# One stored copy of the key parts, its transposes spread out, and a new order of the row scale, the weight scale and GpSimd's work

### What does this kernel compute?

```python
x = x + depool(_layernorm(x), ctx, lens, W_in, ...)
h = layernorm(_layernorm(x), ln1_g, ln1_b)
h = gelu(bitlinear(h, w1, b1))                # act_quant per row, weight_quant per matrix
x = x + bitlinear(layernorm(h, ln2_g, ln2_b), w2, b2)
q = _layernorm(x)
x = x + softmax(q @ K.T / sqrt(32) + b - 1e30 * masked) @ V   # 8 heads of 32
x = x + bit_linear(silu(depthwise_conv1d(bit_linear(_layernorm(x), w1))), w2)

def act_quant_fake(x):
    scale = 127.0 / clip(max(abs(x), axis=-1), 1e-05)
    return clip(round(x * scale), -128.0, 127.0) / scale
def weight_quant_fake(w):
    scale = 1.0 / clip(mean(abs(w)), 1e-05)
    return clip(round(w * scale), -1.0, 1.0) / scale
```

### What does the change do?

The key parts are kept once, in the order low, high, middle; a transpose now turns 64 columns into half of the PSUM partitions, and does so twice where a part was stored twice before. So a group of key tiles takes 16 transposes instead of 8, and three copies of whole key parts (two on GpSimd, one on ScalarE) are gone. Of the six groups, three are turned before q1 and three after the up product; group 1 is copied by VectorE, group 2 by ScalarE between the gelus, the last three by ScalarE after the second hidden tile was turned. VectorE's `weight_scale(1)` goes from ahead of the row scale to behind `q1` and `weight_clip(0)`, `weight_clip(1)` between the first two hidden tiles, and `weight_clip(3)` into the attention loop. GpSimd's `weight_round(1)`, `Klow` and mask wait until `w16` has the first clip; the mask takes the negated bias in one multiply and add.

```diff
@@ tiles
-        KPa, KPb = shared(LIVE_TAIL, HEADS * P, dt=BF16), shared(LIVE_TAIL, HEADS // 2 * P, dt=BF16)
+        KP = shared(LIVE_TAIL, HEADS * 3 * DH, dt=BF16).rearrange("p t (h s d) -> p t h s d", h=HEADS, s=3)
-        Khigh, Khigh2, Kmiddle, Kmiddle2 = (KPa[:, :, :].rearrange("p t (h s d) -> p t h s d", h=HEADS, s=4)[:, :, :, i, :] for i in range(4))
-        Klow, Khigh3 = (KPb[:, :, :].rearrange("p t (h s d) -> p t h s d", h=HEADS, s=2)[:, :, :, i, :] for i in range(2))
+        Klow, Khigh, Kmiddle = (KP[:, :, :, i, :] for i in range(3))
-        K_BANKS = (3, 4, 2)
+        K_BANKS = (3, 4, 2, 0, 1, 7)
...
@@ gpsimd
-            pool.wait_ge(sem["Kh"], 1)
-            g.tensor_copy(Khigh2, Khigh).then_inc(sem["Kcopy"], 1)
+            pool.wait_ge(ld["ld_battn"], 16)
+            g.tensor_scalar(nbattn[:, :], battn[:, 0:1], -1.0, 0.0, ALU.mult, ALU.add).then_inc(sem["g_step"], 1)
             rsqrt(5, rc1[:, :], r1[:, :])
-            g.tensor_copy(Khigh3, Khigh).then_inc(sem["Kcopy"], 1)
...
+            pool.wait_ge(sem["w16"], 1)
             weight_round(1)
-
             pool.wait_ge(sem["Km"], 2)
             g.tensor_tensor(Klow, heads(Krest[:, :, :]), Kmiddle, ALU.subtract).then_inc(sem["Kl"], 1)
+            pool.wait_ge(ld["ld_mrow"], 16)
+            g.tensor_scalar(masktail[:, :], mtail_i[:, :], -1.0, -MASK_STEP, ALU.add, ALU.mult).then_inc(sem["g_step"], 1)
+            pool.wait_ge(sem["g_step"], 2)
+            g.tensor_scalar(masktail[:, :], masktail[:, :], 1.0, nbattn[:, 0:1], ALU.mult, ALU.add).then_inc(sem["maskneg"], 1)
 
             pool.wait_ge(ld["ld_rowf"], 48)
             for t in range(NT):
                 n = N_OF[t]
                 pool.wait_ge(sem["X1"], t + 1)
                 g.tensor_tensor(X1b[0:n, t, :], X1[0:n, t, :], b2[0:n, :], ALU.add).then_inc(sem["X1b"], 1)
-
-            pool.wait_ge(ld["ld_mrow"], 16)
-            pool.wait_ge(ld["ld_battn"], 16)
-            g.tensor_scalar(masktail[:, :], mtail_i[:, :], -1.0, -MASK_STEP, ALU.add, ALU.mult).then_inc(sem["g_step"], 1)
-            pool.wait_ge(sem["g_step"], 1)
-            g.tensor_scalar(masktail[:, :], masktail[:, :], battn[:, 0:1], None, ALU.subtract).then_inc(sem["maskneg"], 1)
...
@@ scalar
-            for part in (Kmiddle, Kmiddle2):
-                A.activation(part, heads(Krest[:, :, :]), ACT.Copy).then_inc(sem["Km"], 1)
+            A.activation(Kmiddle, heads(Krest[:, :, :]), ACT.Copy).then_inc(sem["Km"], 1)
...
             weight_abs(1)
-            for g in range(LIVE_TAIL):
-                keys_turned(g)
-
+            keys_turned(0)
...
             centered(0)
-            keys_turned(LIVE_TAIL)
+            keys_turned(2)
             gelu(2)
...
             centered(1)
-            keys_turned(LIVE_TAIL + 1)
             centered(2)
...
             turned2(1)
+            for g in range(3, KGROUPS):
+                keys_turned(g)
             queries_turned(0)
@@ vector
-            weight_scale(1)
             settled()
             step(quant_scale(sc1[:, :], am1[:, :]))
...
             weight_clip(0)
-            weight_clip(1)
-
+
+            dve.wait_ge(sem["K_ps"], 2)
+            V_.tensor_copy(*turned_keys(1)).then_inc(sem["Kab_v"], 1)
+            weight_scale(1)
...
             hidden(0)
+            weight_clip(1)
             hidden(1)
...
-                           (8, lambda: weight_clip(2)), (11, lambda: queries(HALO)), (12, halo_queries)]
+                           (8, lambda: weight_clip(2)), (14, lambda: weight_clip(3)), (11, lambda: queries(HALO)), (12, halo_queries)]
...
                 last_tiles()
-                if nkt == LIVE_TAIL:
-                    weight_clip(3)
@@ tensor
             def keys_turned(g):
                 if g >= 3:
-                    pe.wait_ge(sem["Kab"], g - 2)
-                o = bank16(K_BANKS[g % 3])
+
+                    pe.wait_ge(sem["hp"], {3: 1, 4: 2, 5: 5}[g])
+                o = bank16(K_BANKS[g])
                 if g < LIVE_TAIL:
-                    pe.wait_ge(sem["Km"], 3)
-                    pe.wait_ge(sem["Kcopy"], 1)
+
+                    pe.wait_ge(sem["Km"], 2)
                     for h in range(HEADS):
-                        last = TR(o[:, h * P:(h + 1) * P], KPa[:, g, h * P:(h + 1) * P], ident16[:, :])
+                        for i in range(2):
+                            last = TR(o[half(i), h * P:(h + 1) * P], KP[:, g, h, 1:3, :].rearrange("p s d -> p (s d)"), ident16[:, :])
...
-            for g in range(LIVE_TAIL):
-                if g == len(K_BANKS):
-                    pe.wait_ge(sem["flag"], 1)
-                    weight_sum(1)
+            for g in range(3):
                 keys_turned(g)
...
+            pe.wait_ge(sem["flag"], 1)
+            weight_sum(1)
             pe.wait_ge(sem["w16"], 1)
-            pe.wait_ge(sem["wrec"], 2)
             for t in range(NT):
                 n = N_OF[t]
                 pe.wait_ge(sem["q1T"], (1, 2, 3)[t])
                 if t == 0:
                     pe.wait_ge(sem["X1"], NT)
+                    pe.wait_ge(sem["wrec"], 2)
                 elif t == HALO:
-                    pe.wait_ge(sem["Kab"], LIVE_TAIL)
+                    pe.wait_ge(sem["Kab"], 1)
...
-            for g in range(LIVE_TAIL, KGROUPS):
+            for g in range(3, KGROUPS):
                 keys_turned(g)
...
             down(0)
             turned2(1)
+            down(1)
             weight_sum(2, 2)
-            down(1)
+            pe.wait_ge(sem["Kab_v"], 1)
             query_parts(0)
+            pe.wait_ge(sem["Kab"], KGROUPS - 1)
```

More of the change, by code:

```diff
@@ L133, in build @@
         b1, ln2_g, ln2_b = (row_h[:, i, :] for i in range(3))
-        battn = sb("battn", 1)
+        battn, nbattn = sb("battn", 1), sb("nbattn", 1)
         convw, convb = sb("convw", HK, 3), sb("convb", HK)
@@ L262, in build @@
                          "out_ps X1 XB X1b q1 q1T_ps q1T dq1 up_ps hp gl nmean gvar r2 w2h sc2 t2 q2 q2T_ps q2T "
-                         "down_ps X2 wabs wsum_ps wrec wround wround_last w16 idx mcol mcol_ps flag maskneg Kh Km Kl Kcopy K_ps Kab zq Qm Ql Q_ps QA QB QT_ps QT halo_q QH "
+                         "down_ps X2 wabs wsum_ps wrec wround wround_last w16 idx mcol mcol_ps flag maskneg Kh Km Kl K_ps Kab Kab_v zq Qm Ql Q_ps QA QB QT_ps QT halo_q QH "
                          "s_ps Sc Ex ET_ps ET pv_ps att attT attT_ps halo_ps X3 q4 q4T_ps q4T dq4 undo_ps undo h_ps hh cv0 cv1 tap cv2_even cv2_odd sl row_ps "
@@ L275, in build @@
         UNDO_BANK, Q4_BANK = (2, 1, 0), (4, 5, 3)
-        WSUM_BANK = (0, 0, 7)
+        WSUM_BANK = (0, 0, 6)
         psD = (bank(2)[:, 0:D], bank(3)[:, 0:D], bank(2)[:, 0:D])
@@ L305, in by_mask, with turned_keys @@
                 part(KT, 0)
+        def turned_keys(g):
+            b = bank16(K_BANKS[g])
+            if g < LIVE_TAIL:
+                return KA[:, :, g * P:(g + 1) * P], b.rearrange("p (h n) -> p h n", h=HEADS)
+            two = slice((g - LIVE_TAIL) * 2 * P, (g - LIVE_TAIL + 1) * 2 * P)
+            return KB[:, :, two], b.rearrange("p (h n) -> p h n", h=HEADS // 2)
         def load_weight(eng, i):
@@ L431, in rest @@
                     g.tensor_scalar(maskneg[:, head], mrest_i[:, :], -1.0, -MASK_STEP, ALU.add, ALU.mult).then_inc(sem["g_step"], 1)
-                    pool.wait_ge(sem["g_step"], 2)
-                    g.tensor_scalar(maskneg[:, head], maskneg[:, head], battn[:, 0:1], None, ALU.subtract).then_inc(sem["rest_mask"], 1)
+                    pool.wait_ge(sem["g_step"], 3)
+                    g.tensor_scalar(maskneg[:, head], maskneg[:, head], 1.0, nbattn[:, 0:1], ALU.mult, ALU.add).then_inc(sem["rest_mask"], 1)
             def to_the_end(nkt, kt0):
@@ L516, in keys_turned @@
                 act.wait_ge(sem["K_ps"], g + 1)
[L517 to L522, removed]
+                o, i = turned_keys(g)
                 A.activation(o, i, ACT.Copy).then_inc(sem["Kab"], 1)
             weight_abs(1)
-            for g in range(LIVE_TAIL):
-                keys_turned(g)
+            keys_turned(0)
             q1T_bank = (5, 6, 7)
@@ L897, in query_parts @@
                     dve.wait_ge(sem["Q_ps"], 2 * t)
-                step(V_.tensor_copy(QPa[:, :, 0::2, :], z.unsqueeze(2).broadcast_to([P, HEADS, 2, DH])))
+                step(V_.tensor_copy(QPa[:, :, 0:2, :], z.unsqueeze(2).broadcast_to([P, HEADS, 2, DH])))
                 settled()
@@ L901, in query_parts @@
                 settled()
-                V_.tensor_copy(QPa[:, :, 1::2, :], qrest[:, :, :].unsqueeze(2).broadcast_to([P, HEADS, 2, DH])).then_inc(sem["Qm"], 1)
+                V_.tensor_copy(QPa[:, :, 2:4, :], qrest[:, :, :].unsqueeze(2).broadcast_to([P, HEADS, 2, DH])).then_inc(sem["Qm"], 1)
                 step(V_.tensor_copy(QPb[:, :, 0, :], z))
                 dve.wait_ge(sem["Qm"], t + 1)
-                V_.tensor_tensor(QPb[:, :, 1, :], qrest[:, :, :], QPa[:, :, 1, :], ALU.subtract).then_inc(sem["Ql"], 1)
```

(30 more changed lines are left out.)

### Where does the old version spend its time?

The page is one execution under the profiler, slowest core; times in us unless marked ns, Lnnn a source line. Parts: engine busy times, 40 slices in busy tenths (PEclk is TensorE's granted clock), DMA queues, the critical chain, the costliest instruction groups (busy, mean ns, idle before and its releaser), DMA issues.

```text
span 155.5 us, 1781 instructions; the slowest of 8 cores (153.5 to 155.5 us)
## 1 busy us (share of the span) xinstructions
PE 96.7 (62%) x538; PEld 58.3 (37%) x538; DVE 102.5 (66%) x268; ACT 79.5 (51%) x142; POOL 46.3 (30%) x65
## 2 busy tenths in 40 slices
PE   0139389732129600666799999999999157634570
PEld 0126155232012300453156667564655144222540
DVE  0765606994999988558797454764372696989620
ACT  0006177499536999952247666454645113661910
POOL 5007722150996015984360000101000103650000
PEclk9999857995555765555558999999999955555559
DMA  4787529999880000000000000000000000000011
GB/s 96 186 167 151 149 57 338 286 230 309 265 272 25 0 0 0 0 0 2 0 0 4 0 2 0 4 0 0 0 0 4 0 0 0 0 2 0 0 42 42
DMA packets 7711, 10.25 MB, mean 66 GB/s; under 512 B 1408, under 2 KB 6272, under 8 KB 7696
## 3 DMA queue, kind: packets, MB, share of 16 engines
q1 hardware_dynamic: 5792, 8.54, 20.5%
q10 hardware_dynamic: 1712, 0.94, 2.6%
q0 software_dynamic: 192, 0.59, 1.1%
HBM read 9.81 MB, written 0.26 MB: 65 GB/s over the span
## 4 chain that ended last, share of the span: by engine, by line
PE 44%; DVE 28%; issue 11%; POOL 9%; ACT 3%; DMA 2%; DVEq 0%; PEldq 0%; POOLq 0%; ACTq 0%
PE banks L1400 11%; PE banks L1381 7%; PE banks L1363 4%; PE banks L1365 4%; PE banks L1196 3%; PE banks L1211 3%; POOL rc L360 2%; DVE arena L812 2%; DVE arena L827 2%; PE banks L1461 2%; DVE arena L1095 2%; POOL arena L408 2%; DMA lens_i<-in_lens 2%; DVE arena L1087 2%; ACT arena L641 2%
## 5 line engine op out<-in xcount | busy, mean ns | idle before, releaser
L1068 DVE CUSTOM_DVE_ANT_0 arena<-banks,masktail 128x512 f32<-128x512 f32 (+1 forms) x17 | 11.7, 686 | 12.7 <-PE banks L1365 12.2
L1400 PE MATMUL banks<-arena,V 128*32 128x128 f32 x128 | 17.8, 285 | 0.0
L605 ACT ACTIVATE arena<-banks 128x512 f32<-128x512 f32 (+1 forms) x17 | 9.7, 571 | 14.7 <-PE banks L1381 14.7
L360 POOL TENSOR_TENSOR rc<-r,halfpow 128x1 f32<-128x1 f32 (+3 forms) x6 | 5.3, 886 | 37.2 <-DVE r L1036 16.6
L596 ACT ACTIVATE arena<-arena,mn 128x512 f32<-128x512 f32 (+1 forms) x17 | 12.2, 717 | 7.1 <-DVE mn L1068 7.1
L1400 PEld LDWEIGHTS banks<-arena,V 128*32 128x32 f32 x128 | 13.1, 113 | 3.2 <-issue 3.0
L1381 PE MATMUL banks<-ident,arena 128*128 128x128 f32 (+1 forms) x68 | 11.8, 299 | 0.3 <-PE banks L1396 0.3
L1381 PEld LDWEIGHTS banks<-ident,arena 128*128 128x128 f32 (+1 forms) x68 | 7.6, 149 | 5.4 <-ACT arena L596 3.9
L1363 PE MATMUL banks<-KA,QA 128*128 128x512 bf16 x16 | 7.3, 456 | 1.8 <-issue 0.8
L1272 PE MATMUL banks<-ident,q 128*128 128x128 bf16 (+1 forms) x24 | 2.4, 260 | 9.4 <-DVE q L866 9.4
L379 POOL TENSOR_SCALAR staged<-staged,wrec 128x2048 f32<-128x2048 f32 x3 | 5.9, 1978 | 7.7 <-DVE wrec L748 7.7
(11 more groups left out here) (231 smaller groups left out, 258.4 us busy)
## 6 DMA issues: line engine op xcount, KB each, us to landing
staged<-in_w SPq DMA_DIRECT2D x4, 1024.0 KB, 16.6
Krow<-in_k SPq DMA_DIRECT2D x1, 512.0 KB, 4.2
row_h<-in_b SPq DMA_DIRECT2D x1, 512.0 KB, 8.8
row_h<-in_ln_g SPq DMA_DIRECT2D x1, 512.0 KB, 10.2
row_h<-in_ln_b SPq DMA_DIRECT2D x1, 512.0 KB, 12.1
V<-in_v SPq DMA_DIRECT2D x1, 512.0 KB, 13.6
KTtail<-in_kT SPq DMA_DIRECT2D x1, 512.0 KB, 15.1
X<-in_x SPq DMA_DIRECT2D x1, 384.0 KB, 5.5
```

What stands on the lines that cost most here:

```text
L360: g.tensor_tensor(out, var, halfpow[0:out.shape[0], 0:out.shape[1]], ALU.pow).then_inc(sem["rstd"], 1)
L605: A.activation(ET[:, i % 2, 0:b - a, 0:n], bank(4 + i % 2)[:, 0:(b - a) * P].rearrange("p (a n) -> p a n", n=P)[:, :, 0:n], ACT.Copy).then ...
L1068: V_.tensor_tensor_reduce(Sc[0:n, u % 2, a * P:b * P], bank(i % 2)[0:n, 0:(b - a) * P], mask[0:n, a * P:b * P], 1.0, 3.0e38, ALU.add, ALU. ...
L1400: last = M(o, v[:, h * DH:(h + 1) * DH], ET[:, i % 2, j - a, :], start=first, stop=final)
```

### What were the times without the change?

| | before |
|---|---|
| time, median of 3 runs | 157.55 us (157.04 to 157.69) |
| profiled execution: its time | 157.28 us |
| profiled execution: span of the slowest core, cores | 155.5 us, 153.5 to 155.5 us |
| busy share: TensorE, VectorE, ScalarE, GpSimd | 62%, 66%, 51%, 30% |
| chain that ended last: TensorE, VectorE, issue, GpSimd, ScalarE | 44%, 28%, 11%, 9%, 3% |
| first up product, first score | 46.46 us, 73.54 us |
| mean granted TensorE clock of the slowest core | 0.745 |

### Faster or slower?

Faster: a run takes 3.2% less time than it did.

The kernel after takes 152.16 us where the one before takes 157.30 us (medians on the same chip). One of the four executions of the kernel after fell in a slower state, 157.69 us with one core 5 us behind the rest, and is not counted. The ratio is 0.968, with an interval from 0.964 to 0.972: 5.0 us, or 3.2%, less.

What follows compares the result with a forecast made beforehand. The prediction took waits through VectorE and GpSimd, from first quantization to first attention score, as the bound. It summed 4.2 us at the first score and 0.5 at the end to 4.7, less a margin: 153.1 us, range 151.2 to 155.2.

Steps and rivals of the forecast that it cites:

- VectorE's way to q1: VectorE before q1: moving the second weight's scale behind q1 takes out 2.1 us of waiting for that weight's sum.
- GpSimd beside VectorE: Around t1 on VectorE: without GpSimd's rounding beside it, about 2.7 us less at t1, an estimated 2 at neighbouring small instructions.
- How early the up product starts: Up product on TensorE: it should begin near 40.9 us instead of 46.46, 5.5 us earlier.
- the second weight's scale as added ahead of the product: VectorE ahead of the up product: the second weight's scale counted as 0.5 us of added work.
- VectorE's new copy of turned keys: VectorE ahead of the up product: one added copy of turned keys costs about 0.8 us.
- What is given back between the product and the first negative mean: Between the first two hidden tiles: the second clip, 2.3 us, costs 1.3 us, leaving 4.2 us at the first score.
- the doubled transposes and the three key copies of ScalarE: Turning the keys on TensorE and ScalarE: this work falls into idle time, with no cost or gain in the sum.
- GpSimd's backlog: GpSimd before the second norm: rival, work stretched to 15 us instead of 8 to 10, giving 158.8 us; slower 0.05.
- The last clip: At the end, the h product no longer waits for the fourth weight's clip; this gives 0.5 us.

### Why was the prediction right, and where its sum was off?

The prediction said 153.1 us with a range from 151.2 to 155.2; 152.16 was measured. The time fell because VectorE ends q1 7.8 us earlier (median of the cores, 45.89 to 38.08), with neither a wait for the second weight's sum nor GpSimd's rounding beside it; that direction and that cause were as predicted, several terms of the sum were not.

**Main cause: VectorE's way to q1.** The prediction held that the scale of the second weight, placed ahead of the row scale, made VectorE wait 2.1 us for a sum it did not need yet, and then let GpSimd's rounding run beside the row scale, t1 and q1. This was right. With that one statement moved in the kernel before, the time fell by 2.8 us; with the old order put back into the kernel after, 4.2 of its 5.0 us were lost. t1 took 3.77 us before and 0.86 after; it took 0.87 us too when GpSimd alone was held back and the wait was left.

**GpSimd beside VectorE.** The prediction priced it at 2.7 us for t1 and 2 us, as an estimate, for the instructions around it. (The 0.35 us that it set against t1's 3.77 are one instruction; three make 1.05, which gives the 2.7.) By the rows of the slowest cores it cost 5.3 us: t1 from 3.77 to 0.86, q1 from 1.52 to 0.68, and the small dq instruction in front of them from 1.73 to 0.20. These are the last two in the kernel before:

```profile
38.84 1.73 DVE L676 TENSOR_SCALAR dq<-am,wq 128x3 f32<-128x3 f32 x1
...
44.28 1.52 DVE L816 TENSOR_SCALAR q<-arena 128x256 bf16<-128x256 f32 x3
```

Where the old order was put back into the kernel after, that dq, on 128 x 3 elements, took 1.74 us and ended at 40.86, 0.03 us behind the rounding, which had begun 0.28 us before it and ended at 40.83. So it stood until GpSimd's instruction was over. The Trainium skill, "SBUF — State Buffer", section "Who interferes with whom", says that VectorE in some modes and GpSimd need the same pair of ports, and that the one that issues first has it for its whole instruction while the other blocks fully; the trace agrees, as the 0.03 us show.

**How early the up product starts.** Predicted 5.5 us earlier, measured 6.9 (median of the cores). 0.6 us of the difference is the under-priced company of GpSimd. 0.5 us is a slip in the sum: it charged the second weight's scale as added ahead of the product, but the same instructions stood ahead of the product before (38.10 to 38.55 us on the slowest core) and only changed places. VectorE's new copy of turned keys took 0.6 us where 0.8 was charged, and h1, which the sum left out, took 0.7 us less (see the key parts). Against this, GpSimd's root ahead of h1 began 0.6 us later in the profile after (medians 31.96 and 32.56); it also began between 31.96 and 32.64 in the four profiles with the old key parts, so nothing here shows that this belongs to the change.

**What is given back between the product and the first negative mean** (the start of the second norm, behind both hidden tiles). Predicted 1.3 us for the second clip between the hidden tiles; measured 2.8 (6.9 of gain at the product, 4.1 at the negative mean). The clip itself took 3.6 us instead of the 2.3 that it took before. GpSimd stood beside it both times, but in another order: before, the mask step was the one that stretched, to 3.35 us; after, GpSimd's low key part had begun 0.6 us ahead of the clip, and the clip's first instruction took 2.61 us instead of 1.21 and ended 1.1 us behind that step. The errors at the product and at the clip nearly cancel, and that is luck: 4.2 us were predicted at the first score, 3.8 measured (median).

**The key parts.** The prediction said that the doubled transposes and the three key copies of ScalarE fall into idle time, and gave the new storage no share in the gain. The copies did find idle time (ScalarE still idles 1.02 us ahead of the first queries), but the sum had no term for what the old copies had cost, and this step failed. It cost in two places. With the scale alone moved in the kernel before, ScalarE's four key copies held q1T until 42.2 us on the slowest core and the product until 42.3 (median; 39.7 with the whole change), and the time stood at 154.31 us. And h1, ahead of the row maximum, ran beside GpSimd's last copy of the high key part; these are the lines of the kernel before, then that of the kernel after, where the copy is gone:

```profile
32.79 1.04 POOL L375 COPY arena<-arena 128x1024 bf16<-128x1024 bf16 x1
32.95 1.95 DVE L800 SCALAR_TENSOR_TENSOR arena<-arena,rc,row_d 128x256 f32<-128x256 f32 x3
```

```profile
34.65 1.26 DVE L797 SCALAR_TENSOR_TENSOR arena<-arena,rc,row_d 128x256 f32<-128x256 f32 x3
```

h1 took 1.94 or 1.95 us on every core of the four profiles with the old copies and 1.26 or 1.27 on every core of the four without. These 0.7 us about pay for VectorE's new copy of turned keys, 0.6 us.

The early product pays only if hidden stands ahead of the clip, since the clip has to wait about 2 us for GpSimd's rounding: with the clip ahead of hidden in the kernel after, 1.3 us were lost (the interval of that run reaches 1.1 us to either side; from the row maximum to the first negative mean it took 1.3 us longer); with the scale and the clip moved but the old key copies kept, nothing was gained on the moved scale alone (154.58 us). So these 1.3 us need the new storage and the clip's place together; how they divide between ScalarE's and GpSimd's copies no run separates.

**GpSimd's backlog**, the strongest way to a slower kernel: stretched to 15 us, it would have held up the second norm. From the start of the rounding to the end of the last of GpSimd's sums it took 9.8 us on the slowest core, as the prediction's 8 to 10 had it, and GpSimd then waited 1.00 us for VectorE. That way was not taken.

**The last clip.** The fourth weight's clip, moved into the attention loop so that the product behind the last quantization need not wait for it, was predicted to give 0.5 us; with it put back the kernel took 153.10 us, 0.9 more by the ratios, of which the waiting row shows 0.5.

The sum by the runs: 2.8 us for the moved scale alone and 0.9 for the last clip leave 1.3 of the 5.0 for the key storage and the clip's place. The parts lean on each other, so the shares hold in this sequence only.

### What carries over to other kernels?

A long GpSimd instruction beside a chain of short VectorE instructions can hold them up one after the other (dq, t1 and q1 took 7.0 us here beside GpSimd's work and 1.7 without it); look for equal work elsewhere in the same trace at a fraction of the duration, and move the statement that releases GpSimd, not only GpSimd's work. Before moving a scale or a clip, follow both of its ends: holding GpSimd's rounding back until q1 gave 4.1 us at the product and 0.9 us at the end, because the clip waited for the same rounding. And when two changes are each worth nothing measurable alone, look whether each feeds the same wait from another side.

### What did the runs show that I had not expected?

The core that is slowest may be chosen by a load. In the profile after, the keys landed on the slowest core at 29.0 us, where four of the other cores began to use them at 24.7 to 25.1; VectorE waited 1.88 us behind that load there; its row maximum began at 35.94 us (median of the cores 34.98), and its span was 150.3 us (median 149.45). The chain that ended last holds 7.51 us of that load. The core that was slowest before, core 5, gained 6.1 us, against 5.0 in the time.

TensorE's granted clock moved a stage by 0.7 us between two cores of one execution. In the run with the fourth weight's clip back at its old place, the score products of core 0 took 0.39 us from 78.97 us on, 8.6 us behind its first score; on core 1 one still took 0.61 us at 79.78, 9.0 us behind its first. From the first score to the product behind the last quantization core 0 took 54.9 us, core 1 55.6, with TensorE busy 47.45 and 48.14 us of it. The granted clock was 1.00, the upper of its two levels (2.4 GHz), from 78.9 to 82.5 us on core 0; on core 1 it was 0.50, the lower one (1.2 GHz), until 80.3 and 1.00 from 80.8. Before, it was about 0.5 on both from the first score on, while TensorE ran the same kinds of products. What decides the moment of the rise these runs do not show.
